# A feed-forward stage with one expert per token: tokens sorted by expert into tiles of 256 slots, in place of all experts for all tokens

## The edit

Only the third feed-forward stage is rewritten. Tokens are normalised, and the router and the argmax run for all 3200 of them first. Each token gets a slot: its place within its expert, plus the expert's first tile times 256. Every expert's list is rounded up to whole tiles of 256 slots, so 20 tiles always suffice; they are worked on as 10 pairs. 32 indirect transfers, of 100 rows of 528 bytes each, write tokens to their slots. For each pair, two indirect transfers fetch the weights of its two tiles from a table of 1024 rows of 1088 numbers, by row numbers that VectorE has computed. A pair takes 54 matmuls of 256 columns, and 4 indirect transfers of 128 rows write its results to the tokens' rows in DRAM, from which they are read back and added to x. The mask on GpSimd and the 0/1 rows are gone, and the weights are laid out as rows on the host.

```diff
@@ the function of the third stage goes, with its caller @@
-def ffn_phase(nc, name, x, ident, w, kind, gate, scratch):
...
+EXPERT_TILE = 256
+EXPERT_TILES = (B * S + 8 * (EXPERT_TILE - 1)) // EXPERT_TILE
+
+
+def sorted_ffn_phase(nc, name, x, ident, w, gate, rows_by_slot, rows_by_token):
+
+    E = 8
+    I = 352
+    COLS = 2 * I + 3 * D
+    TILES = EXPERT_TILES // 2
+    PAIR = 2 * EXPERT_TILE
+    CH = ((0, D), (D, D), (2 * D, I - 2 * D))
+    UNITS_ = len(CH) * TILES
+    SPLIT_LAG, DOWN_LAG, Y_LAG, TURN_LAG = 1, 2, 2, 3
...
+        raw = sb("raw", [D, 2, 2, COLS])
+        w_hi, w_lo = sb("w_hi", [D, 3, 2, COLS], F32R), sb("w_lo", [D, 3, 2, COLS], F32R)
...
+            sp.wait_ge(blank_made, 2)
+            sp.dma_start(rows_by_slot.rearrange("(a p) r -> p a r", p=D), bc(blank[:, :], 1, 4 * TILES)).then_inc(inited, 16)
+            sp.wait_ge(sent_in, 16 * B)
+            for t in range(TILES):
+                sp.dma_start(got[:, t, :, :], rows_by_slot[t * PAIR:(t + 1) * PAIR].rearrange("(j p) r -> p j r", p=D)
+                             ).then_inc(got_in[t], 16)
+            for i in range(2):
+                sp.wait_ge(put[i], 64 * len(range(i, TILES, 2)))
+            for q in range(QUARTERS):
+                sp.dma_start(back[:, q * QB * D:(q + 1) * QB * D],
+                             rows_by_token[0].rearrange("(s b) d -> s (b d)", b=B)[:, q * QB * D:(q + 1) * QB * D]
+                             ).then_inc(back_in[q], 16)
...
+            def send(b):
+                pool.indirect_dma_start(rows_by_slot, bass.IndirectOffsetOnAxis(ap=slots[:, b:b + 1], axis=0), sent[:, b, :], None,
+                                        bounds_check=PAIR * TILES - 1, oob_is_err=False).then_inc(sent_in, 16)
+
+            def weights_load(t):
+                if t >= 2:
+                    pool.wait_ge(w_split, 2 * (t - 1))
+                for a in range(2):
+                    pool.indirect_dma_start(raw[:, t % 2, a, :], None, w["rows"],
+                                            bass.IndirectOffsetOnAxis(ap=lines[:, 2 * t + a:2 * t + a + 1], axis=0),
+                                            bounds_check=E * D - 1, oob_is_err=False).then_inc(raw_in[t % 2], 16)
+
+            pool.wait_ge(numbered, 1)
+            pool.wait_ge(inited, 16)
+            pool.wait_ge(slots_ready, 1)
+            for b in range(QB):
+                send(b)
+            pool.wait_ge(lines_ready, 1)
+            weights_load(0)
+            for b in range(QB, B):
+                send(b)
+            weights_load(1)
+            for t in range(TILES):
+                if t + 2 < TILES:
+                    weights_load(t + 2)
+                if t >= 1:
+                    pool.wait_ge(y_done, t)
+                    for j in range(4):
+                        pool.indirect_dma_start(rows_by_token.rearrange("k t d -> (k t) d"),
+                                                bass.IndirectOffsetOnAxis(ap=got[:, t - 1, j, D:D + 1].bitcast(U32), axis=0),
+                                                yg[:, (t - 1) % 2, j, :], None, bounds_check=B * S - 1,
+                                                oob_is_err=False).then_inc(put[(t - 1) % 2], 16)
+            pool.wait_ge(y_done, TILES)
+            for j in range(4):
+                pool.indirect_dma_start(rows_by_token.rearrange("k t d -> (k t) d"),
+                                        bass.IndirectOffsetOnAxis(ap=got[:, TILES - 1, j, D:D + 1].bitcast(U32), axis=0),
+                                        yg[:, (TILES - 1) % 2, j, :], None, bounds_check=B * S - 1,
+                                        oob_is_err=False).then_inc(put[(TILES - 1) % 2], 16)
...
+            def round_weights(t, a):
+                act.wait_ge(raw_in[t % 2], 32 * (t // 2 + 1))
+                if t >= 3:
+                    act.wait_ge(down_done, NC_ * (t - 2))
+                act.activation(w_hi[:, t % 3, a, :], raw[:, t % 2, a, :], ACT.Copy).then_inc(rounded, 1)
...
+            for n in range(NBLK):
+                copy_x(n)
+            for a in range(2):
+                round_weights(0, a)
+            split_x(0)
+            for u in range(UNITS_):
+                t, c = divmod(u, NC_)
+                if c < 2 and t + 1 < TILES:
+                    round_weights(t + 1, c)
+                if c == 2 and t + 1 < TILES:
+                    split_x(t + 1)
+                if u >= SPLIT_LAG:
+                    round_hidden(u - SPLIT_LAG)
+                if closes(u - Y_LAG) is not None:
+                    result(closes(u - Y_LAG))
+                silu(u)
+            round_hidden(UNITS_ - 1)
+            result(TILES - 1)
...
+            def normalise(n):
+                for j in range(BLK):
+                    b = n * BLK + j
+                    nc.vector.tensor_scalar(sent[:, b, 0:D], x[:, b, :], mean[:, b:b + 1], rstd[:, b:b + 1],
+                                            ALU.subtract, ALU.mult).then_inc(xn_ready, 1)
...
+            def expert_bases():
+                dve.wait_ge(counted, 1)
+                step(nc.vector.tensor_tensor(full[:, :, :], bc(p_y[:, 0, 0:E], 2, MOST), bc(steps_of[:, :], 1, E), ALU.is_gt))
+                step(nc.vector.tensor_reduce(tiles[:, :], full[:, :, :], AX.X, ALU.add))
+                step(nc.vector.tensor_tensor(below[:, :, :], lower[:, :, :], bc(tiles[:, :], 1, E), ALU.mult))
+                step(nc.vector.tensor_reduce(base[:, :], below[:, :, :], AX.X, ALU.add))
+                mark(nc.vector.tensor_tensor(ends[:, :], base[:, :], tiles[:, :], ALU.add))
+
+            def slots_of_tokens():
+                dve.wait_ge(place_ready, QUARTERS)
+                for q in range(QUARTERS):
+                    at = p_q[q][0:S, QB * E:2 * QB * E].rearrange("p (b e) -> p b e", b=QB)
+                    mark(nc.vector.scalar_tensor_tensor(place[:, q * QB:(q + 1) * QB, :], bc(base[0:S, :], 1, QB), float(EXPERT_TILE),
+                                                        at, ALU.mult, ALU.add))
+                dve.wait_ge(dve_step, steps["at"])
+                step(nc.vector.tensor_tensor(place[:, :, :], place[:, :, :], chosen[:, :, :], ALU.mult))
+                step(nc.vector.tensor_reduce(slot_f[:, :], place[:, :, :], AX.X, ALU.add))
+                nc.vector.tensor_copy(slots[:, :], slot_f[:, :]).then_inc(slots_ready, 1)
+
+            def lines_of_tiles():
+                step(nc.vector.tensor_tensor(over[:, :, :], bc(ends[:, :], 1, EXPERT_TILES), bc(numbers[:, :], 2, E), ALU.is_le))
+                step(nc.vector.tensor_reduce(expert[:, :], over[:, :, :], AX.X, ALU.add))
+                step(nc.vector.tensor_scalar(expert[:, :], expert[:, :], float(E - 1), float(D), ALU.min, ALU.mult))
+                step(nc.vector.tensor_scalar(expert[:, :], expert[:, :], lane[:, 0:1], None, ALU.add))
+                nc.vector.tensor_copy(lines[:, :], expert[:, :]).then_inc(lines_ready, 1)
...
+            def finish(t):
+                dve.wait_ge(y_turned, t + 1)
+                if t >= 2:
+                    dve.wait_ge(put[t % 2], 64 * (t // 2))
+                nc.vector.tensor_copy(yg[:, t % 2, :, :], p_w[:, :].rearrange("p (j d) -> p j d", j=4)).then_inc(y_done, 1)
...
+            choose(QUARTERS - 1)
+            dve.sem_inc(total_ready, 1)
+            expert_bases()
+            slots_of_tokens()
+            lines_of_tiles()
+            for a in range(2):
+                split_weights(0, a)
+            low_x(0)
+            for u in range(UNITS_):
+                t, c = divmod(u, NC_)
+                if c < 2 and t + 1 < TILES:
+                    split_weights(t + 1, c)
+                if c == 2 and t + 1 < TILES:
+                    low_x(t + 1)
+                if u >= SPLIT_LAG:
+                    hidden_low(u - SPLIT_LAG)
+                hidden(u)
+                if closes(u - TURN_LAG) is not None:
+                    finish(closes(u - TURN_LAG))
+            hidden_low(UNITS_ - 1)
+            finish(TILES - 1)
+            for q in range(QUARTERS):
+                dve.wait_ge(back_in[q], 16)
+                at = x[:, q * QB:(q + 1) * QB, :].rearrange("p b d -> p (b d)")
+                nc.vector.scalar_tensor_tensor(at, back[:, q * QB * D:(q + 1) * QB * D], gate, at, ALU.mult, ALU.add)
...
+            def gate_up(u):
+                t, c = divmod(u, NC_)
+                o, r = CH[c]
+                if c == 0:
+                    pe.wait_ge(gl_ready, t + 1)
+                    pe.wait_ge(w_split, 2 * t + 2)
+                if u == 0:
+                    pe.wait_ge(slots_ready, 1)
+                if needed(u - 1):
+                    pe.wait_ge(silu_ready, u - 1)
+                for k, bank in enumerate((p_g[u % 2], p_u[u % 2])):
+                    if k == 1 and needed(u - 1):
+                        pe.wait_ge(h_ready, u - 1)
+                    for a in range(2):
+                        at = k * I + o
```

(48 more changed lines are left out.)

737 lines of the change are left out of this document (230 added, 507 removed).

## The program it belongs to

```python
def _L2_ffn_ref(hidden_states, router_w, gate_w, up_w, down_w):
    S, B, H, I, E = (64, 2, 128, 352, 8)
    router_logits = jnp.einsum('sbh,eh->sbe', hidden_states, router_w)
    routing_indices = jnp.argmax(router_logits, axis=-1)
    out = jnp.zeros_like(hidden_states)
    for e in range(E):
        mask = (routing_indices == e)[..., None]
        xe = jnp.where(mask, hidden_states, 0.0)
        g = jnp.einsum('sbh,ih->sbi', xe, gate_w[e])
        u = jnp.einsum('sbh,ih->sbi', xe, up_w[e])
        ye = jnp.einsum('sbi,hi->sbh', jax.nn.silu(g) * u, down_w[e])
        out = out + jnp.where(mask, ye, 0.0)
    return out
...
x = x + jnp.tanh(g_xattn[2]) * _L2_xattn_ref(...)
x = x + jnp.tanh(g_ffn[2]) * _L2_ffn_ref(_layernorm(x, axis=-1), L2_ffn_router_w, L2_ffn_gate_w, L2_ffn_up_w, L2_ffn_down_w)
x = x + jnp.tanh(g_xattn[3]) * _L3_xattn_ref(...)
```

## Where the time went without the edit

| what | value |
|---|---|
| time, median of 3 runs | 6056.58 us |
| the profiled execution's own time | 6093.18 us |
| its span in the profile | 6091.3 us |
| mean granted TensorE clock of that span | 0.953 of full speed |
| PE busy | 5522.7 us (91% of the span) |
| VectorE, ScalarE, GpSimd busy | 4343.1, 3245.3, 1635.1 us |
| packets of the software DMA queue | 5632, 4.23 MB, 0.3% of 16 engines |

### Profiler output for the unedited kernel

One profiled execution on the slowest core, in us unless ns is written; L12 is line 12 of the kernel. 1 busy time (PEld: TensorE's weight loads), 2 busy tenths in 40 slices (PEclk: granted clock), 3 DMA queues, 4 the chain that ended last, 5 costly groups with the idle time before them and its releaser, 6 DMA issues. The chain is left out here.

```text
span 6091.3 us, 115199 instructions
## 1 busy us (share of the span) xinstructions
PE 5522.7 (91%) x40832; PEld 3651.4 (60%) x40832; DVE 4343.1 (71%) x12054; ACT 3245.3 (53%) x4801; POOL 1635.1 (27%) x1239
## 2 busy tenths in 40 slices
PE   6999999996849999999999979795997999999996
PEld 3666666665725555555555558575884565666553
DVE  6778877875756666666666668566677878777784
ACT  3666666664524444444444456443553666666664
POOL 2222222222322222222222125102662222222220
PEclk8999999997969999999999989897997999999997
DMA  3323332322233333333333145593323323333230
GB/s 78 79 67 77 74 78 66 76 53 64 61 96 77 76 76 83 78 75 76 76 83 78 43 97 102 132 265 104 114 90 75 74 65 74 72 68 78 65 69 13
DMA packets 173966, 494.33 MB, mean 81 GB/s; under 512 B 35532, under 2 KB 102787, under 8 KB 173214
## 3 DMA queue, kind: packets, MB, share of 16 engines
q1 hardware_dynamic: 167782, 482.96, 32.7%
q0 software_dynamic: 5632, 4.23, 0.3%
HBM read 262.38 MB, written 12.97 MB: 45 GB/s over the span
## 5 line engine op out<-in xcount | busy, mean ns | idle before, releaser
L850 PE MATMUL a_max<-a_stack,a_qblk 96*100 96x482 f32 (+1 forms) x4608 | 2003.5, 455 | 113.4 <-DVE a_mx L671 34.7
L550 ACT ACTIVATE a_probs<-a_scores 128x800 f32<-128x800 f32 (+1 forms) x1536 | 1280.9, 837 | 1018.2 <-PE a_scores L867 652.5
L863 PE MATMUL a_scores<-a_qblk,a_stack 128*128 128x400 f32 (+1 forms) x4608 | 1378.4, 372 | 5.8 <-POOL a_qblk L455 2.8
L665 DVE CUSTOM_DVE_ANT_0 a_dump<-a_max,a_mqf 100x482 f32<-100x482 f32 (+1 forms) x1536 | 978.7, 657 | 425.8 <-PE a_max L850 394.5
L850 PEld LDWEIGHTS a_max<-a_stack,a_qblk 96*100 96x100 f32 x4608 | 767.7, 167 | 745.1 <-issue 206.7
L671 DVE CUSTOM_DVE_ANT_0 a_dump<-a_max,a_penq 100x482 f32<-100x482 f32 (+1 forms) x1536 | 956.1, 657 | 275.2 <-PE a_max L850 254.5
L657 DVE TENSOR_REDUCE a_mx<-a_max 100x1 f32<-100x482 f32 (+1 forms) x1536 | 941.6, 655 | 259.8 <-PE a_max L850 242.0
L879 PE MATMUL a_pv<-a_probs,a_v_aug 128*32 128x200 f32 x18432 | 1052.2, 340 | 4.2 <-ACT a_probs L548 2.1
L863 PEld LDWEIGHTS a_scores<-a_qblk,a_stack 128*128 128x128 f32 (+1 forms) x4608 | 840.0, 186 | 181.1 <-issue 52.6
L548 ACT ACTIVATE a_probs<-a_scores,a_kbias 128x800 f32<-128x800 f32 (+1 forms) x768 | 697.0, 926 | 409.4 <-PE a_scores L863 409.0
L879 PEld LDWEIGHTS a_pv<-a_probs,a_v_aug 128*32 128x32 f32 x18432 | 458.6, 108 | 476.6 <-issue 309.3
(11 more groups left out here) (434 smaller groups left out, 7216.1 us busy)
## 6 DMA issues: line engine op xcount, KB each, us to landing
a_stack<-a_khi SPq DMA_DIRECT2D x768, 180.5 KB, 3.3
a_ctxT<-in_ctxT_dram SPq DMA_DIRECT2D x128, 722.0 KB, 14.5
a_stack<-a_klo SPq DMA_DIRECT2D x384, 180.5 KB, 3.6
f_wb<-weights_by_token SPq DMA_DIRECT2D x16, 1600.0 KB
f_wb<-weights_by_token SPq DMA_DIRECT2D x64, 400.0 KB, 6.2
a_ctxn<-in_ctxn_dram SPq DMA_DIRECT2D x32, 704.0 KB
a_mt_i<-in_mask1T_dram SPq DMA_DIRECT2D x32, 600.0 KB
a_mq_i<-in_mask_dram SPq DMA_DIRECT2D x32, 564.1 KB
```

The lines of the kernel that those rows point to most:

```text
L550: act.activation(out_, in_, ACT.Exp, scale=scale).then_inc(sc_free, 1)
L665: nc.vector.tensor_tensor_reduce(dump[:, k % 2, 0:n], src, mqf[:, b % 2, o:o + n], 1.0, -3.0e38, ALU.mult, ALU.max, out_).then_inc(mx_free, 1)
L850: pe.matmul(to[0:S, 0:n], qblk[0:96, b % 2, HALF * h + head, :], stack[0:96, b % 2, g, o:o + n], start=True, stop=True).then_inc(mx_full, 1)
L863: ins = pe.matmul(out_, stack[:, b % 2, 2 * h + g, kt * D:kt * D + r], qblk[:, b % 2, HALF * h + 4 * g:HALF * h + 4 * g + 4, :].rearrange( ...
```

## Measured

The edit saved 2.7% of the run time.

| kernel | median | lowest to highest |
|---|---|---|
| before | 6056.91 us | 6056.18 to 6062.41, 4 runs |
| after | 5896.13 us | 5889.56 to 5899.58, 4 runs |

The ratio is 0.973, with a 95% interval of 0.9718 to 0.9741: 161 us less. The two profiled spans differ by more (6091.3 and 5887.6 us), mainly because the profiled execution of before spent 35 us more in the first feed-forward stage (333.7 us and 298.6 us), whose code is the same in both. So the stage itself is compared, not the span.

A forecast was written before the change was run, and what follows sets the result against it. The prediction took PE to bound the old stage and GpSimd the new pairs. Its terms, 95 + 100 + 29 = 224 us against 391, 167 less, minus a few us for clock, gave 5896 us, range 5868 to 5935.

The forecast's parts named there:

- the addition for the clock: New stage: a few us taken off the 167 us gain for a cooler clock after the idle stretch.
- The old stage is held by TensorE: Old third feed-forward stage, 391 us: main part is PE's, busy 311 of 340 us, matmuls at 0.20 us.
- 95 us before the first product: New stage's opening: the matmuls start some 95 us into the stage.
- The four terms named for it: New stage's opening: 19 us less perhaps 8; router to slots 27; sends and two fetches 45; readying first pair 9.
- 100 us for the pairs and 6 to drain: New stage's ten pairs: 10 us each, 100 in all, with fetches late at times; then draining takes 6 us.
- GpSimd and not PE setting the pace: New stage's pairs: GpSimd's puts and fetches, not PE's matmuls, set the pace at 10 us per pair.
- 9 us were put for the four puts and two fetches of a pair: GpSimd's issue in each pair: four puts at 1.49 us and two fetches, 9 us.
- 23 us for the last puts and the way back: New stage's end: last puts 6 us, then about 17 us from last put to last update for one stream.
- The way to the other side: New stage's weight fetches, 11 MB at 40 GB/s: pairs take 278 us, kernel 6068 us; chance of slower 0.02.

## Review

### Why the prediction was right, and which terms were off

**The main cause.** The stage got faster because its matmuls fell from 1584 of 400 columns to 540 of 256. In the old kernel with its mask taken out, where TensorE was busy 288 of 292 us, leaving out 720 of the 1584 matmuls took 131 us off, 0.18 us for each. The mask's removal is the smaller part: the old kernel without it, with all its matmuls, took 6007.7 us, 52.5 less than with it. The two together would have won far more than the 161 us measured, had the sorting been free. It is not: in the new stage of 232 us TensorE starts on the first pair only 97.8 us in, where the old stage had its first product after 32 us, and the tail behind the last product's copy is 19 us more.

**The agreement of the total is in part luck.** Predicted was 5896 us, measured 5896.1. The stage was summed up to 224 us, and about 6 us were added to the time for a cooler clock. The stage took 232.2 us: 3 us more than forecast before the first product, 9 more for the pairs, 4 less behind them. So the addition for the clock paid mostly for weights that came late. The clock's own part that the trace shows is 1.7 us in each of three pairs.

**The old stage is held by TensorE: mostly right.** The prediction read TensorE's 311 busy us of 340 as the limit. With the mask gone the same matmuls took 292 us at full clock. So about 50 us were waits that came from GpSimd's mask and the transfers of its 0/1 rows, and with 12 of the 22 chunks and the mask in place the gain was only 83 us. The prediction didn't depend on it, as it took the whole old stage and built the new one from its parts, but a forecast by "matmuls times 0.20 us" would have missed by 60 us: it would have put 144 us for those ten chunks.

**95 us before the first product: close, 97.8 measured.** The four terms named for it, 11 us to the first normalised block (19 less 8), 27, 45 and 9, add up to 92 and not 95. The statistics took 9.5 us: without a loop 32 of them take 6.3 us. Router, argmax and slots took 33.9 us where 27 were put: VectorE waited up to 4.2 us at a time for the logits and the counts. The queue of 32 sends and two fetches took 45.1 us where 45 were put, and what follows it 8.3 where 9 were put; GpSimd began 1.0 us after the slots. With 16 sends left out, the stretch from the slots to the first pair shrank by 21.6 us, so the issue of each send lies on the path in full.

**100 us for the pairs and 6 to drain: too little, 115.2 measured from the first product on.** This is the mis-sized term. The prediction named the fetch that stands behind the puts of an earlier pair, and that is the reason of the loss: three times VectorE stood still for 6.6 to 8.0 us for late weights, 22.4 us in all. With the fetches moved ahead of the puts the ten pairs took 94.5 us and not 115.9, the stage 210.2 us and the kernel 5878.7. But "GpSimd and not PE setting the pace" at 10 us per pair was wrong. GpSimd itself stood still for 8.5 us and more before the puts of every second pair. Pairs went at 8.2 us, with TensorE and VectorE both over nine tenths busy, or waited for a fetch in the wrong place. The price of GpSimd's work was off too: 9 us were put for the four puts and two fetches of a pair, at 1.49 us a put as in the first stage; here an undisturbed put took 1.29 us and the six 7.8 us. Only with the fetches moved does the queue set the pace, at 9.4 to 10.8 us for six transfers, because some issues then take 2.2 to 2.7 us. A lower clock came on top: 0.59 in the pair after a wait, which took 9.9 us and not 8.2.

**23 us for the last puts and the way back: too much, 19.2 measured.** The last put was issued at 4352.95, and x was done 13.7 us later, where 17 were put. The update of a quarter takes 1.28 us for one stream of rows, where the first stage with two streams took 2.60; the 17 was put without a row of its own, as a part of that stage's 22.5 us.

**The way to the other side did not come about.** It had the weight fetches run at the sends' 40 GB/s, 53 KB in each 1.3 us. A fetch of 557 KB took GpSimd no longer than a send, 1.3 us, and the 1.1 MB of a pair were there 6.9 us after their issue began, 160 GB/s. With eight of ten pairs not fetched at all the stage took 202.5 us, 30 us less than in the change, and 22 of these came with the order alone.

### What to carry to other kernels

A queue that issues in program order makes a prefetch as late as the wait in front of it: when a gather and a scatter share GpSimd, put the gather for a later step ahead of the wait for this step's result. Look also for a wait that feeds itself: here the results of a pair were copied out behind the weights of a later one, so that each late fetch delayed the next but one. Count an indirect transfer of 100 to 128 rows as 1.3 us of GpSimd's time (1.5 in the first stage for 125 rows), whether a row has 528 bytes or 4352, and as up to 3.0 us where large VectorE subtractions ran beside it. Ask what could run beside the first block of them; here nothing did, and TensorE was idle for 55 us. An engine that is busy for nine tenths of a stage can still hide a second limit at almost the same height, which shows as soon as its work shrinks.

### What the runs showed of the hardware

- In the new stage the issue time of an indirect transfer did not grow with the length of the row: 0.99 us and 0.30 between issues for 100 rows of 528 bytes, 0.98 and 0.30 for 128 rows of 512 bytes, 1.02 and 0.30 for 128 rows of 4352 bytes. In the first stage 125 rows took 1.19; why is open.
- Single issues took 2.7 us. In the kernel with the fetches moved ahead, the put issued at 4267.06 began 0.1 us after a 1088-wide subtraction of VectorE whose operands both lie in SBUF, with a 512-wide one behind it, and ended 0.9 us after the second of the two (4268.86). The put at 4252.20 in the trace of the change shows the same distances: subtractions from 4252.10 to 4253.98, end at 4254.88. In the kernel with only two fetches one put in each of seven pairs began 0.03 to 0.10 us after such a subtraction and took 2.7 us, and in the last three pairs, which have no such subtraction beside them, all twelve took 0.98. That the two engines contend for a port is not shown by a run of its own. The Trainium skill, "SBUF — State Buffer", section "Who interferes with whom", states that a VectorE instruction with two SBUF inputs contends with a GpSimd instruction that reads SBUF; the trace agrees, with 2.7 us for 1.0, as far as such a coincidence can show it.
- TensorE's granted clock stood at 0.50, its lower level of 1.2 GHz, while it was idle between the slots and the first pair. It stood at 0.50 again after TensorE had been idle for 7.0 us, and at 0.59 on average over the pair after that wait, at 1.00 over the next 2.3 us; in the kernel with only two fetches, where no wait came, it stood at 1.00 for pair after pair.
